# An attention and mixture-of-experts block on one core: three q/k group loads moved behind the last projection store, and a group's loads reordered over the two partition halves

## The chip, the core and the metric

The kernel runs on one core of a Trainium2 chip. The metric is the device time of one execution in microseconds. Five engines work beside each other: TensorE (PE; PEld is its weight load), VectorE (DVE), ScalarE (ACT), GpSimd (POOL) and SyncE (SP), which issues every DMA of this kernel on one hardware queue.

## What is computed

```python
x = x + attn(layernorm(x))     # x: 4 x 1024 x 128, 16 heads of 8, causal softmax
x = x + ffn(layernorm(x))      # 8 experts of 64, top 2 by router, plus a shared expert of 128
# attn: q, k, v = projections of the normalised x
scores = einsum('bhqk,bhsk->bhqs', q, k) * scale        # masked above the diagonal
attn_out = einsum('bhqs,bhsk->bhqk', softmax(scores), v)
return einsum('hdv,bhsv->bsd', o_w, attn_out)
```

## The kernel before

Every engine has a program of its own, written out by hand, and semaphores join them. Three stages follow each other.

**Projections.** The 4096 tokens are worked in 8 chunks of 512, called c0 to c7 here; two chunks make a batch of 1024 tokens. For each chunk DVE and POOL normalise the tokens (`xn`), PE turns them and multiplies them by the three weights, ACT copies q and k from PSUM as a rounded high part into `qk_split`, DVE puts the rest beside it, and ACT copies v. SP then stores q and k of the chunk to DRAM (`store_parts`, tensors `q_parts` and `k_parts`, 512 KB each). `qk_split` has two slots, so ACT may only write chunk c when the stores of chunk c-2 have landed (`split_stored`). Between the chunks, POOL clears the fixed rows of `q_ext` and `k_ext` (`set_fixed_rows`).

**Attention.** The 16 heads are worked in 4 groups of 4 heads per batch. `load_group` brings q and k of a group back from DRAM into `q_ext` and `k_ext`, with the heads' rows on partitions 0 to 31 and 64 to 95: 8 DMAs of 128 KB for one group, each into 16 partitions of one half. A group's scores are computed twice: once to find the row maxima (PE into PSUM, DVE reduces, 20 "max units"), and once shifted by the maxima (PE, then ACT's exp, then PE's product with v). The maxima of group n+1 are found while group n's exponentials run. Ahead of the first group stands the **lead**: 26 max units (6 early ones and all 20 of group 0, the last 6 of the 26 on group 1), without exponentials beside them. The lead ends when the maxima of group 0 have gone through DRAM back into `q_ext` as rows (`load_max`: `m_rows`), which the first shifted scores need.

**Experts.** The output projection, the second layernorm, the router and the experts, again by chunks of 512 tokens.

SP's program sets the order of the DMAs. In it, the loads of group 0 stood behind the store of c2, those of group 1 behind the store of c3, and those of groups 2 and 3 behind the store of c7; `load_max` of group 0 follows them. PE's lead begins when q and k of all chunks are split (`rest_ready`), and when groups 0 and 1 are loaded:

```python
            pe.wait_ge(rest_ready, 4 + 2 * NC)
            pe.wait_ge(v_psum_free, 2 + NC)
            pe.wait_ge(fixed_set, 2 * PAIR)
            pe.wait_ge(qk_loaded[0], LOADS * 16)
            pe.wait_ge(qk_loaded[1], LOADS * 16)
            for number, u in enumerate(LEAD_UNITS):
```

Of ACT's projection step, the wait that the prediction speaks of is this one:

```python
                a.wait_ge(qkv_ready, c + 1)
                a.wait_ge(split_stored[par], (1 + i) * STORES * 16)
```

Of the kernel before, what the change touches and what calls it, by code (L numbers as in the profile page):

```python
# [26 lines left out]
B, S, D = 4, 1024, 128  # L27
# [16 lines left out]
HG = 4  # L44
G = H // HG
NG = B * G
HW = P // HG
PARTS = 2
PAIR = 2
ROWS = P // PAIR  # L50
# [5 lines left out]
LOADS = 2 * PARTS * PAIR  # L56
# [7 lines left out]
CPB = S // CH  # L64


def block_kernel(nc, x, wq, wk, wv, wo, router, eg, eu, ed, sg, su, sd, out):
    with ExitStack() as ctx:
# [3 lines left out]
        def sem(name):  # L72
            return ctx.enter_context(nc.semaphore(name))
# [123 lines left out]
        qk_loaded = [sem(f"qk_loaded{g}") for g in range(G)]  # L197
# [61 lines left out]
        def off(t, part, *pairs):  # L259
            lo = (part - 1) * BANK  # L260
            return ("off", t, pairs, part, lo, min(lo + BANK, t * P))

        def diag(t):
            return ("diag", t)
# [4 lines left out]
        EARLY_UNITS = [off(3, 1, 0), off(1, 1, 0, 1), off(3, 1, 1), diag(2), diag(0), off(2, 1, 0, 1)]  # L269
# [6 lines left out]
        LEAD_N = len(LEAD_UNITS)  # L276
# [70 lines left out]
        def _(sp):  # L347
# [23 lines left out]


            def load_group(b, g):
                for r in range(PAIR):
                    heads, tokens, base = slice(g * HG + r, (g + 1) * HG, PAIR), bass.ds(b * S, S), r * ROWS
                    for p in range(PARTS):
                        sp.dma_start(q_ext[base + p:base + KS:PARTS, g, :, :].bitcast(F32),
                                     q_parts[:, :, heads, tokens].rearrange("a i h n -> (a i) h n")) \
                            .then_inc(qk_loaded[g], 16)
                        sp.dma_start(k_ext[base + p * PARTS * DK:base + (p + 1) * PARTS * DK, g, :, :].bitcast(F32),  # L380
                                     k_parts[heads, :, :, tokens].rearrange("h i c n -> (i c) h n")) \
                            .then_inc(qk_loaded[g], 16)
# [40 lines left out]
            def store_parts(c, par):  # L423

                for w, to in ((0, q_parts.rearrange("a i h n -> (i h) a n")), (1, k_parts.rearrange("h i c n -> (h i) c n"))):
                    sp.wait_ge(rest_ready, 4 + 2 * c + w + 1)
                    sp.dma_start(to[:, :, bass.ds(c * CH, CH)], qk_split[:, par, w, :, :].bitcast(F32)).then_inc(split_stored[par], 16)
# [4 lines left out]
                sp.wait_ge(split_stored[par], 2 * STORES * 16)  # L432
            for c in range(CPB, NC):
                store_parts(c, c % 2)
                if c - CPB < 2:
                    load_group(0, c - CPB)
            for g in range(2, G):
                load_group(0, g)
            for par in range(2):
                sp.wait_ge(split_stored[par], (1 + NC // 2) * STORES * 16)  # L440
# [3 lines left out]
            def stage2(b, last):  # L444
                if last:
                    load_l(0, B - 1)
                for g in range(G):
                    n = b * G + g
                    if last and g == G - 2:
                        store_linv(0, B - 1, 1)  # L450
                        load_ol(0, 0, 0)
                        load_ol(1, 0, 1)
                    if not (last and g == G - 1):
                        sp.wait_ge(max_taken, LEAD_N + n * UNITS + (LATE if last and g == G - 2 else TURN) + 1)
                        load_max((g + 1) % G, n + 1)
                    else:
                        sp.wait_ge(a_ready, 1)
                        load_ol(2, 1, 0)
                    sp.wait_ge(scores_ready, (n + 1) * EXPS)
                    if not last:  # L460
                        load_group(b + 1, g)
                    sp.wait_ge(o_copied, 2 + 2 * n + 2)
                    store_o(b, g)
# [13 lines left out]
            with sp.Fori(0, (NC - 4) // 2) as i:  # L477
                for half in range(2):
                    c = i * 2 + half
# [248 lines left out]
        def _(pe):  # L728
# [48 lines left out]
            def turn_max(slot, turn_slot, turned):  # L777

                to = (2 + PAIR * slot) * BANK + TURN_COL
                pe.wait_ge(max_step, turned)  # L780
                return nc.tensor.transpose(ps[0:HG * ST, to:to + P],  # L781
                                           max_all[:, turn_slot, :, :].rearrange("p r c -> p (r c)"), ident[:])

            def max_unit(u, slot, g):

                if u[0] == "off":
                    _, t, pairs, _, lo, hi = u
                    for at, s in enumerate(pairs):
                        mm = score_pair(slot, at * (hi - lo), KMAX, (q_ext, t), (k_ext, lo, hi), g, s)
                    return mm  # L790
                for s in range(HG // PAIR):
                    for t in (u[1], u[1] + 1):
                        col = (s * 2 + t - u[1]) * P
                        score_pair(slot, col, KMAX, (q_ext, t), (k_ext, t * P, (t + 1) * P), g, s, start=col == 0)
                for r in range(PAIR):
                    mm = nc.tensor.matmul(slot_banks(slot, CH)[:, r, :], identb[:],  # L796
                                          causal[:].rearrange("p c n -> p (c n)"), start=False, stop=True,
                                          skip_group_check=True)
                return mm
# [29 lines left out]
            pe.wait_ge(v_psum_free, 2 + NC)  # L829
            pe.wait_ge(fixed_set, 2 * PAIR)  # L830
            pe.wait_ge(qk_loaded[0], LOADS * 16)
            pe.wait_ge(qk_loaded[1], LOADS * 16)
            for number, u in enumerate(LEAD_UNITS):
                slot = number % SLOTS
                if number >= SLOTS:
                    pe.wait_ge(max_taken, number - SLOTS + 1)
                mm = max_unit(u, slot, 0 if number < LEAD_N - len(EARLY_UNITS) else 1)
                if number == LEAD_TURN:
                    mm = turn_max(slot, 0, 1)
                mm.then_inc(max_scores, 1)  # L840
# [85 lines left out]
            for _, which, _ in CARRIED:  # L926
                value_piece(NG - 1, G - 1, *which)
# [73 lines left out]
        def _(v):  # L1001
# [63 lines left out]
            def take_max(u, slot, mslot):  # L1065

                if u[0] == "diag":
                    to = max_parts[:, mslot, 0, :, :].rearrange("p r (s t) -> p r s t", t=ST)[:, :, :, u[1]:u[1] + 2]
                    scores = slot_banks(slot, CH).rearrange("p r (c n) -> p r c n", n=P)
                else:  # L1070
                    _, t, pairs, part, lo, hi = u
                    to = max_parts[:, mslot, part, :, :].rearrange("p r (s t) -> p r s t", t=ST)[:, :, pairs[0]:pairs[-1] + 1, t]
                    scores = slot_banks(slot, len(pairs) * (hi - lo)).rearrange("p r (s n) -> p r s n", n=hi - lo)
                return nc.vector.tensor_reduce(to, scores, axis=AX.X, op=ALU.max)  # L1074
# [200 lines left out]
```

## Time and profile before

| | us |
|---|---|
| median of 3 runs | 674.36 |
| lowest and highest of them | 673.98, 676.43 |
| the profiled execution: its own time | 676.2 |
| its span, first to last instruction | 674.5 |

The profile shows one execution. Times in it are counted from the span's start; 1.7 us of the execution's own time lie outside the span. "A <- B" behind an idle time says that A's engine stood still until B was done.

### The profile page before, as it was taken

How to read it: one execution, taken by the hardware profiler on the slowest of the kernel's cores; microseconds unless marked ns; L12 is line 12 of the kernel's file. 1: busy time of each engine (PE TensorE's matmuls, PEld its weight loads, DVE VectorE, ACT ScalarE, POOL GpSimd, SP SyncE). 2: the span in 40 equal slices, each digit the busy share in tenths (PEclk: the TensorE clock that was granted, in tenths of full speed). 3: DMA queues.
4: the chain of work that ended last, by engine and by line, in shares of the span. 5: the costliest groups of instructions: out<-in, count | busy, mean ns of one | idle time of the engine just before them, and what ended most of it. 6: DMA issues, size and time to landing. Idle time of an engine off the chain costs nothing.

```text
span 674.5 us, 13552 instructions
## 1 busy us (share of the span) xinstructions
PE 609.6 (90%) x4436; PEld 309.2 (46%) x4436; DVE 505.8 (75%) x768; ACT 383.6 (57%) x469; POOL 173.4 (26%) x344
## 2 busy tenths in 40 slices
PE   4846889999999799999989999799987799999997
PEld 2523434444444244444434444344433366666664
DVE  6947968888888578888868888688862277777774
ACT  2511046777776467777657776567776544444441
POOL 4387112231222113213212132122224211111110
PEclk9975559999999699999989999899999999999999
DMA  8799200440421204133040340400051003111001
GB/s 199 235 223 260 35 1 7 71 74 8 73 57 23 68 10 74 26 51 76 7 73 23 54 76 6 84 4 11 11 164 41 9 5 110 47 47 47 16 17 32
DMA packets 32516, 41.32 MB, mean 61 GB/s; under 512 B 6352, under 2 KB 21584, under 8 KB 32400
## 3 DMA queue, kind: packets, MB, share of 16 engines
q1 hardware_dynamic: 32464, 40.59, 26.5%
q8 instruction: 37, 0.61, 0.4%
q14 instruction: 15, 0.12, 0.1%
HBM read 25.10 MB, written 15.47 MB: 60 GB/s over the span
## 4 chain that ended last, share of the span: by engine, by line
PE 74%; DVE 10%; issue 5%; ACT 4%; DMA 4%; POOL 1%; SPq 1%; DVEq 0%; POOLq 0%; ACTq 0%
PE ps L773 30%; PE ps L812 21%; DVE max_parts L1074 7%; PE ps L952 5%; PE ps L954 5%; PE ps L964 5%; PE ps L796 4%; ACT probs_long L682 3%; DMA k_parts<-qk_split 3%; PE ps L850 1%; PE ps L946 1%; PE ps L866 1%; DVE qk_split L1033 1%; PE ps L859 1%; PE ps L781 1%
## 5 line engine op out<-in xcount | busy, mean ns | idle before, releaser
L1074 DVE TENSOR_REDUCE max_parts<-ps 128x2 f32<-128x1024 f32 (+4 forms) x320 | 350.7, 1116 | 76.0 <-PE ps L773 61.6
L682 ACT ACTIVATE probs_long<-ps 128x1024 f32<-128x1024 f32 (+2 forms) x288 | 269.1, 953 | 160.1 <-PE ps L773 158.9
L773 PE MATMUL ps<-k_ext,q_ext 62*128 62x128 f32 (+3 forms) x1152 | 156.6, 345 | 23.5 <-DVE qk_split L1033 7.1
L773 PE MATMUL ps<-q_ext,k_ext 64*128 64x512 f32 (+3 forms) x768 | 152.1, 423 | 11.8 <-DVE max_parts L1074 7.8
L584 POOL TENSOR_SCALAR_AFFINE_SELECT probs_long<-probs_long 128x256 f32<-128x256 f32 x192 | 76.7, 406 | 330.2 <-ACT probs_long L682 330.1
L812 PE MATMUL ps<-probs_long,v_ext 128*32 128x512 f32 (+3 forms) x1280 | 151.9, 547 | 0.0
L773 PEld LDWEIGHTS ps<-k_ext,q_ext 62*128 62x128 f32 x1152 | 101.1, 201 | 89.3 <-ACT probs_long L682 31.9
L773 PEld LDWEIGHTS ps<-q_ext,k_ext 64*128 64x128 f32 x768 | 69.1, 190 | 141.2 <-DVE max_parts L1074 78.5
L707 ACT ACTIVATE silu<-ps 128x512 f32<-128x512 f32 x40 | 23.9, 597 | 53.9 <-PE ps L954 53.8
L964 PEld LDWEIGHTS ps<-down_w,act 128*128 128x128 f32 x320 | 40.4, 192 | 8.5 <-issue 7.7
L964 PE MATMUL ps<-down_w,act 128*128 128x128 f32 x320 | 42.7, 276 | 0.1
L952 PE MATMUL ps<-xn_t,gate_w 128*128 128x512 f32 x80 | 42.4, 613 | 0.0
L954 PE MATMUL ps<-xn_t,up_w 128*128 128x512 f32 x80 | 41.7, 603 | 0.0
L812 PEld LDWEIGHTS ps<-probs_long,v_ext 128*32 128x32 f32 x1280 | 25.5, 109 | 35.0 <-issue 22.6
L796 PE MATMUL ps<-causal,identb 128*128 128x512 bf16 x128 | 41.3, 406 | 0.0
L682 ACT ACTIVATE probs_short<-ps 128x1024 f32<-128x1024 f32 (+1 forms) x32 | 26.0, 812 | 10.7 <-PE ps L773 9.1
L584 POOL TENSOR_SCALAR_AFFINE_SELECT probs_short<-probs_short 128x256 f32<-128x256 f32 x64 | 24.8, 409 | 25.6 <-ACT probs_short L682 25.6
L1206 DVE TENSOR_TENSOR gated<-silu,ps 128x512 f32<-128x512 f32 x32 | 22.0, 686 | 5.2 <-ACT silu L707 5.2
L1209 DVE TENSOR_TENSOR act<-gated,ps 128x512 f32<-128x512 f32 x32 | 22.0, 688 | 3.6 <-PE ps L946 0.5
L954 PEld LDWEIGHTS ps<-xn_t,up_w 128*128 128x128 f32 x80 | 15.5, 194 | 19.7 <-issue 19.7
L632 ACT ACTIVATE qk_split<-ps 128x512 fp32r<-128x512 f32 x16 | 8.7, 595 | 27.2 <-DMA k_parts<-qk_split 16.9
L652 ACT ACTIVATE o_sb<-ps 128x512 f32<-128x512 f32 x32 | 19.2, 599 | 1.8 <-PE ps L812 1.8
(92 smaller groups left out, 406.7 us busy)
## 6 DMA issues: line engine op xcount, KB each, us to landing
q_ext<-q_parts SPq DMA_DIRECT2D x64, 128.0 KB, 4.1
k_ext<-k_parts SPq DMA_DIRECT2D x64, 128.0 KB, 4.3
q_parts<-qk_split SPq DMA_DIRECT2D x8, 512.0 KB, 2.8
k_parts<-qk_split SPq DMA_DIRECT2D x8, 512.0 KB, 3.9
x_all<-L_attn_X SPq DMA_DIRECT2D x8, 256.0 KB, 4.2
o_dram<-o_sb SPq DMA_DIRECT2D x64, 32.0 KB
o_in<-o_dram SPq DMA_DIRECT2D x8, 256.0 KB, 3.1
linv_in<-linv_dram SPq DMA_DIRECT2D x8, 256.0 KB, 3.7
```

The lines of the kernel that those rows point to most:

```text
L584: nc.gpsimd.affine_select(out=diag, in_=diag, compare_op=ALU.is_ge, fill=0.0, base=0, pattern=[[0, PAIR], [1, P]], channel_multiplier=-1). ...
L682: nc.scalar.activation(heads.rearrange("p (s r) n -> p r s n", r=PAIR), slot_banks(slot, len(pairs) * (hi - lo)) .rearrange("p r (s n) -> ...
L707: nc.scalar.activation(silu[:, (par + j) % 2, :], bank(GATE_BANK[(par + j) % 2]), ACT.Silu) \
L773: mm = nc.tensor.matmul(ps[:, to:to + hi - lo], left_of[rows, g, s, left_at * P:(left_at + 1) * P], right_of[rows, g, s, lo:hi], start=sta ...
L796: mm = nc.tensor.matmul(slot_banks(slot, CH)[:, r, :], identb[:], causal[:].rearrange("p c n -> p (c n)"), start=False, stop=True, skip_gr ...
L812: mm = nc.tensor.matmul(ps[h * HW:(h + 1) * HW, lo:hi], v_ext[:, g % 2, k, h, :], probs(k, h, lo, hi), start=k == 0, stop=k == (LOWER if l ...
L952: nc.tensor.matmul(bank(GATE_BANK[slot]), gate_w[:, j * P:(j + 1) * P], xn2_t[:, par, :], start=True, stop=True)
L954: nc.tensor.matmul(bank(UP_BANK[slot]), up_w[:, j * P:(j + 1) * P], xn2_t[:, par, :], start=True, stop=True).then_inc(gate_ready, 1)
L964: mm = nc.tensor.matmul(ps[:, to:to + P], act[:, j, t * P:(t + 1) * P], down_w[:, j, :], start=j == 0 and t == 0, stop=j == FT - 1, skip_g ...
L1074: return nc.vector.tensor_reduce(to, scores, axis=AX.X, op=ALU.max)
L1206: nc.vector.tensor_tensor(gated[:, slot, :], silu[:, slot, :], up, ALU.mult).then_inc(gate_up_free, 1)
L1209: nc.vector.tensor_tensor(act[:, j, :], gated[:, slot, :], bank(COEF_BANK), ALU.mult) \
```

## The change

SP now issues only group 0's loads among the projection stores (behind the store of c2). The loads of groups 1, 2 and 3 follow the store of c7. Inside a group the two loops are exchanged: for each part `p`, the q load of the lower half, the q load of the upper half, then the two k loads, where before the four loads of one half preceded the four of the other. PE waits for group 1 in the lead only at the first unit that reads it. `load_group` is also the function that loads the groups of the later batches, in the loop over batches; there only its inner order changes.

```diff
             def load_group(b, g):
-                for r in range(PAIR):
-                    heads, tokens, base = slice(g * HG + r, (g + 1) * HG, PAIR), bass.ds(b * S, S), r * ROWS
-                    for p in range(PARTS):
+                tokens = bass.ds(b * S, S)
+                for p in range(PARTS):
+                    for r in range(PAIR):
+                        heads, base = slice(g * HG + r, (g + 1) * HG, PAIR), r * ROWS
                         sp.dma_start(q_ext[base + p:base + KS:PARTS, g, :, :].bitcast(F32),
                                      q_parts[:, :, heads, tokens].rearrange("a i h n -> (a i) h n")) \
                             .then_inc(qk_loaded[g], 16)
+                    for r in range(PAIR):
+                        heads, base = slice(g * HG + r, (g + 1) * HG, PAIR), r * ROWS
                         sp.dma_start(k_ext[base + p * PARTS * DK:base + (p + 1) * PARTS * DK, g, :, :].bitcast(F32),
...
             for c in range(CPB, NC):
                 store_parts(c, c % 2)
-                if c - CPB < 2:
-                    load_group(0, c - CPB)
-            for g in range(2, G):
+                if c == CPB:
+                    load_group(0, 0)
+            for g in range(1, G):
                 load_group(0, g)
...
             pe.wait_ge(qk_loaded[0], LOADS * 16)
-            pe.wait_ge(qk_loaded[1], LOADS * 16)
             for number, u in enumerate(LEAD_UNITS):
+                if number == LEAD_N - len(EARLY_UNITS):
+                    pe.wait_ge(qk_loaded[1], LOADS * 16)
                 slot = number % SLOTS
```

On SP, before the change, from the two stores of c3 (L427) to the two of c4, the rows read:

```order
L427 DMA q_parts<-qk_split 128x2x512
L427 DMA k_parts<-qk_split 256x1x512
L377 DMA q_ext<-q_parts 16x2x1024
L380 DMA k_ext<-k_parts 16x2x1024
L377 DMA q_ext<-q_parts 16x2x1024
L380 DMA k_ext<-k_parts 16x2x1024
L377 DMA q_ext<-q_parts 16x2x1024
L380 DMA k_ext<-k_parts 16x2x1024
L377 DMA q_ext<-q_parts 16x2x1024
L380 DMA k_ext<-k_parts 16x2x1024
L427 DMA q_parts<-qk_split 128x2x512
L427 DMA k_parts<-qk_split 256x1x512
```

With the change, from the stores of c3 (L430 now) on, the same queue reads as follows, up to the first half of group 1's loads:

```order
L430 DMA q_parts<-qk_split 128x2x512
L430 DMA k_parts<-qk_split 256x1x512
L430 DMA q_parts<-qk_split 128x2x512
L430 DMA k_parts<-qk_split 256x1x512
L430 DMA q_parts<-qk_split 128x2x512
L430 DMA k_parts<-qk_split 256x1x512
L430 DMA q_parts<-qk_split 128x2x512
L430 DMA k_parts<-qk_split 256x1x512
L430 DMA q_parts<-qk_split 128x2x512
L430 DMA k_parts<-qk_split 256x1x512
L378 DMA q_ext<-q_parts 16x2x1024 x2
L383 DMA k_ext<-k_parts 16x2x1024 x2
```

The eight loads of group 1 have moved from between c3 and c4 to behind c7, ahead of the 16 loads of groups 2 and 3.

On PE, the lead's first unit (before, with its waits) stands behind the turn of `wo_order`, and its first matmul waits for both groups:

```order
L764 MATMUL ps<-ident,wo_order 128x128 [waits wo_ordered]
L773 MATMUL ps<-k_ext,q_ext 128x384 [waits qk_loaded0,fixed_set,qk_loaded1,v_psum_free,rest_ready]
L773 MATMUL ps<-k_ext,q_ext 128x384
L773 MATMUL ps<-k_ext,q_ext 128x128 x4
L773 MATMUL ps<-k_ext,q_ext 128x384 x2
```

With the change the wait for group 1 stands at the lead's 21st unit, the second L776 group of these rows, just ahead of the turn of the joined maxima (L784):

```order
L776 MATMUL ps<-k_ext,q_ext 128x128 x7
L799 MATMUL ps<-causal,identb 128x512 x2
L776 MATMUL ps<-k_ext,q_ext 128x384 [waits max_taken,qk_loaded1]
L776 MATMUL ps<-k_ext,q_ext 128x384
L776 MATMUL ps<-k_ext,q_ext 128x128 [waits max_taken]
L776 MATMUL ps<-k_ext,q_ext 128x128 x3
L784 MATMUL ps<-ident,max_all 32x128 [waits max_step]
```

PE's instructions themselves, and their order, are the same; one wait has moved by 20 units.

## Rows read from the trace of the kernel before

**Rows 1.** The page: the span, and TensorE's granted clock in 40 slices.
```profile
span 674.5 us, 13552 instructions
...
PEclk9975559999999699999989999899999999999999
```

**Rows 2.** Chain of work that ended last, 18 to 56 us: start us, us, what.
```profile
32.95 7.11 DMA k_parts<-qk_split
40.14 0.61 ACT qk_split L632
...
42.09 11.21 DMA k_parts<-qk_split
53.38 0.61 ACT qk_split L632
...
55.35 0.68 PE ps L773
```

**Rows 3.** SP's issues in order of time: start us, us of issuing, line, transfer.
```profile
39.11 0.42 SPq L427 DMA_DIRECT2D q_parts<-qk_split  x1
...
55.91 0.64 SPq L377 DMA_DIRECT2D q_ext<-q_parts  x1
...
67.00 0.32 SPq L380 DMA_DIRECT2D k_ext<-k_parts  x1
80.81 0.31 SPq L386 DMA_DIRECT2D m_rows<-neg_max  x1
82.28 0.57 SPq L391 DMA_DIRECT2D q_ext<-m_rows  x2
```

**Rows 4.** DVE and PE in order of time, normalising c7 and projecting c6, c7.
```profile
33.37 7.19 DVE L1026 TENSOR_SCALAR xn<-x_all,mv,rstd 128x128 f32<-128x128 f32 x4
...
40.62 1.12 PE L740 MATMUL ps<-ident,xn 128*128 128x128 f32 x4 [6.44 <-DVE xn L1026]
...
41.53 3.09 PE L750 MATMUL ps<-xn_t,w_t 128*128 128x512 f32 x4
...
45.35 1.88 PE L750 MATMUL ps<-xn_t,w_t 128*128 128x512 f32 x4
...
47.07 1.05 PE L752 MATMUL ps<-w_t,xn_t 128*128 128x128 f32 x8
```

**Rows 5.** Stretches: length, busy us by engine, clock, DMA share, GB/s (last number).
```profile
40.20:47.00 6.80, 6.38 (x20) 3.77 (x21) 1.66 (x4) 2.11 (x4) 6.68 (x3) 0.72 1.03 118
47.00:50.80 3.80, 1.23 (x10) 0.92 (x8) 0.00 (x0) 0.00 (x0) 0.58 (x1) 1.00 1.02 374
...
59.00:71.20 12.20, 10.18 (x41) 4.64 (x40) 11.12 (x10) 0.00 (x0) 10.60 (x4) 0.50 0.95 156
```

**Rows 6.** The last store of `k_parts` (issued at 55.33): issue to landing.
```profile
DMA to landing us min/median/max: 3.8/3.8/3.8
```

**Rows 7.** DVE's groups of instructions in 55.3 to 86.3 us: count | busy, mean ns | idle.
```profile
L1074 DVE TENSOR_REDUCE max_parts<-ps 128x2 f32<-128x1024 f32 (+4 forms) x26 | 26.9, 1095 | 3.4 <-PE ps L796 2.5 <-PE ps L773 0.9
```

**Rows 8.** In order of time: PE's first shifted scores, ACT's first exponentials of groups 0, 1, 2.
```profile
86.81 0.63 PE L773 MATMUL ps<-q_ext,k_ext 64*128 64x512 f32 x2
...
87.54 1.02 ACT L682 ACTIVATE probs_long<-ps 128x1024 f32<-128x1024 f32 x1 [32.42 <-PE ps L773]
...
117.82 1.02 ACT L682 ACTIVATE probs_long<-ps 128x1024 f32<-128x1024 f32 x1 [0.84 <-PE ps L773]
...
144.26 1.02 ACT L682 ACTIVATE probs_long<-ps 128x1024 f32<-128x1024 f32 x1 [0.90 <-PE ps L773]
```

**Rows 9.** Stretches around three idle times of PE; columns as in rows 5.
```profile
51.00:55.30 4.30, 0.00 (x0) 0.00 (x0) 2.58 (x4) 3.21 (x7) 0.18 (x1) 0.50 0.83 322
...
504.00:505.00 1.00, 0.00 (x0) 0.00 (x0) 0.00 (x0) 1.00 (x2) 0.35 (x1) 1.00 0.00 0
519.40:521.60 2.20, 0.00 (x2) 0.00 (x0) 2.20 (x4) 0.70 (x2) 1.87 (x3) 1.00 0.01 2
...
522.00:523.00 1.00, 1.00 (x6) 0.67 (x6) 0.00 (x0) 0.00 (x0) 0.00 (x0) 0.50 0.00 0
```

## The prediction, made before the result was known

> **What bounds the kernel now.** I read the page first. TensorE's granted clock is near full except in slices 3 to 6 of the 40 (7555: 34 to 101 us, mostly half) and in a few single slices later [rows 1]; the change works at the start of that stretch. So I took the chain of work that ended last there, in order of time [rows 2]. The reader should see two DMAs in it: a store of `k_parts` issued at 32.95 that takes 7.11 us, and one issued at 42.09 that takes 11.21 us. The first is c3's, and ACT's copy of c5 waits for it (40.14); the second is c5's, and ACT's copy of c7 waits for it (53.38). From that copy to the lead's first matmul at 55.35 it is 1.97 us: one copy, DVE's two splits, PE. So today the lead starts when c5's store has landed.
>
> Then SP's issues show why that store is late [rows 3]. c4's store is only issued at 39.11, behind group 1's eight issues, and c5's, issued at 42.09 [rows 2], has c4's and all of group 1 ahead of it in the one queue. The stretches price these [rows 5]: while group 1 moved (40.2 to 47.0) the queue carried 118 GB/s, while c4's store moved (47.0 to 50.8) 374 GB/s, and while groups 2 and 3 moved (59.0 to 71.2) 156 GB/s, each at a DMA share of about 1. A store of a chunk (2 x 512 KB, 1.05 MB) is so worth 2.8 us of the queue, a group's loads (8 x 128 KB, the same bytes) 6.7 us at 156 and 8.9 us at 118.
>
> **Moving group 1 out of the projections.** c3's store keeps its place behind group 0 and lands at 40.06, as now. c4's is issued right behind it (where group 1's first load stood) and lands 2.8 us later, at 42.9. c5's is issued at 42.09 as now, since it waits for DVE's split of c5, which waits for c3's landing; it lands 2.8 us after c4's or 3.8 us after issue [rows 6], at 45.9 at the latest.
>
> What is late next is PE. c7 is normalised by four DVE instructions that take 7.19 us, to 40.56; PE turns it at 40.62, projects c6 from 41.53 and c7 from 45.35, and the last of c7's matmuls ends at 47.07 + 1.05 = 48.12 [rows 4]. None of this waits for a store that moves (c6 needs c4's split, c7 needs c5's, and both are done by 42.09, when c5's store is issued), so it stays. ACT's copy of c7 can then start at 48.12, 2.2 us after c5's store. c6's copy and split come before it: c4's store (42.9) is down before c6's matmuls end, as c7's begin at 45.35, and c6's copies and splits need no more than the same 1.97 us, to about 47.4. So the lead starts at 48.12 + 1.97 = 50.09 instead of 55.35: **5.26 us earlier**.
>
> Bounds of this term. Above, none: with every store instantaneous PE still ends at 48.12. Below: a store behind a group took 7.11 us; if c5's took that too it would land at 49.2, 1.1 us after PE, and the term were 4.2. PE itself projected c6 at half clock (3.09 us for four matmuls) and c7 at full (1.88 us) [rows 4]; all at half would cost 1.2 us, and the term were 4.0. I take 5.26, as the row stands.
>
> **The loads, now in one block of 24.** Behind c7's store (issued at 55.33, now at 50.07, landed 3.8 us later at 53.9) stand 24 x 128 KB = 3.15 MB. PE now asks for group 1 at the 21st of the lead's 26 units; the lead takes 31.5 us to the first shifted scores (55.35 to 86.81 [rows 2, 8]), so that is about 24 us in, near 74. At 156 GB/s group 1 is there at 60.6, at 118 GB/s at 62.8. Free, with 11 us to spare. SP needs 16 issues from 55.91 to 67.3 today [rows 3], so 24 take 17 us, from 50.7 to 67.8, and it is free for `load_max`, which it issues at 80.81 today, 75.55 then. That small store goes into the same queue behind the loads, and here is the tight place: at 156 GB/s the loads end at 53.9 + 20.2 = 74.1, 1.5 us before it. After it, m_rows goes out in 1.47 us (80.81 to 82.28); the way back is 0.57 us of issuing and, as an estimate from the way out, 1.47 again: 3.5 us in all, to 84.3, and the first shifted scores start at 86.81, so 2.5 us more are spare. Cost 0 at 156 GB/s. At 118 GB/s the loads end at 80.6, the rows are there at 84.1 against 81.55, and 2.5 us of the gain go back. I take 156, since these are the same loads, after the same store, as in the row.
>
> **The exchanged loops.** The trace has no load in that order. It moves the same 8 DMAs of the same size, so SP's issuing is as before. If alternating halves moves faster, the loads end sooner, which nothing waits for: c3's store would land before 40.06, but PE's turn of c7 still waits for DVE's 40.56. If it moves slower, the place above is hit. In the later batches a group's loads are issued more than a group's 26.4 us [rows 8] ahead of use, and 6.7 or 8.9 us lie well inside that. Cost 0. The Trainium skill ("DMA: Bandwidth & Descriptors", section "Rules for kernel authors") says of two transfers to disjoint partition halves that they serialize, and advises against it; by that rule the rate stays what the rows show and this half of the change is worth nothing. No row here has such a pair; the sum stands by either.
>
> **The lead.** 26 units, 26.9 of the 31.5 us DVE's reductions [rows 7]; none is changed. Cost 0.
>
> **Sum.** 676.2 (the profiled execution) - 5.26 = 670.9. The runs' median, 674.36, lies 1.8 us below that execution; the same step from it gives **669.1**, which I predict.
>
> **Rivals.** *Smaller or no gain.* The loads of three groups in a row go at 118 GB/s, as group 1's did: 674.36 - 2.8 = 671.6. For it: that rate is in the trace. Against it: the two groups that followed a last store, as all three do now, went at 156. The change could also do nothing, if c5's store were held by its own size and not by group 1: 674.4. Against it: 374 GB/s while c4's moved.
>
> *Slower.* The exchanged order makes the loads slow. Place: m_rows behind 24 loads, with the first shifted scores waiting at 81.55. The rows arrive at 53.9 + 3.15 MB / rate + 3.5. At 107 GB/s they are 5.26 us late and the gain is gone; below 96 GB/s the kernel is over 3.4 us slower. At 90 GB/s they are 10.8 us late: 674.36 + 5.5 = 679.9. For it: loads of 16 partitions already move at less than half of a store's rate, so where they land matters. Against it: the slowest stretch in the trace, 118 GB/s, is still above the point.
>
> *Faster than forecast.* Today PE stands from 48.12 to 55.35, the clock is at half by 51.0 [rows 9], and the lead and the start of group 0 run at half, until near 100 [rows 1]. With the change PE stands for only about 2 us. If the clock held, the lead could come down at most to DVE's 26.9 us from 31.5, and group 0 from 117.82 - 87.54 = 30.28 to the next group's 26.44 [rows 8]: up to 8.4 us more, 660.7. Against it: elsewhere PE stood for 2.2 us (519.4 to 521.6), the clock was at half right behind it, and only a stand of 1.0 us (504 to 505) left it full [rows 9]; and at full clock PE would wait for DVE in most of the lead. The Trainium skill ("TensorE: Matmul & The Clock Gate", section "HAM oscillation — how this bites in real kernels") blames DMA waits between bursts of matmuls for lost clock. By that rule the shortened wait might keep it, which is this rival's time; the rows on the 2.2 us stand speak against it.
>
> **How the numbers follow.** Forecast 0.71, smaller gain 0.13, no effect 0.04, slower 0.05, clock kept 0.07. The forecast's own range: 4.0 to 5.26 us of gain, up to 0.6 more if the lead's first units still run at full clock, and about 1 us on both sides, as the shown runs lie 2.5 us apart: 667.5 to 671.4. The range for 8 in 10 leaves out the clock rival below and the slower and the no-effect rivals above, and takes in the 118 GB/s bound: 666.8 to 672.3. Half a percent, 3.4 us, is about what a measurement of this kernel tells from no change. Faster by more: nearly all of the forecast, under half of the smaller gain, and the clock rival, 0.78. Within: 0.17. Slower: 0.05.
>
> **What the changed profile would show.** c4's store issued by 34 and c5's landed before 47; ACT's copy of c7 released by PE's matmul and not by a DMA; the lead's first matmul near 50.1; group 1's loads issued from about 51, and no wait of PE for them; m_rows issued near 75.5 and the first shifted scores near 81.5, released by DVE's last maxima. From there all should be as before, 5.3 us earlier. It is wrong if ACT still waits for `k_parts` at c7, if the first shifted scores wait for m_rows, or if the clock is full in the lead.

## The result, and the profile after

The changed kernel takes **671.72 us** (median of 15 runs, 669.74 to 674.90), the kernel before beside it 674.85 (15 runs, 672.54 to 678.15): ratio 0.9959 [0.9940, 0.9979], which is 2.8 us less [1.4, 4.0] (the two medians lie 3.1 apart). The forecast was 669.1, from a step of 5.26 us. The direction held and so did the wide range (666.8 to 672.3); the forecast's own range, 667.5 to 671.4, was missed by 0.3, and the step came out little more than half as large. The forecast had given 0.78 to a gain of over 3.4 us; what came lies in the part to which it gave 0.17. The profiled execution took 671.5.

The page of the changed kernel, to be held against [rows 1]: the span, and the granted clock in 40 slices.

```profile
span 669.8 us, 13495 instructions
...
PEclk9975569999999799999999999899999999999999
```

The half-clock slices are still there (7556), so the lead and group 0 run as slowly as before. What has changed is what ends ahead of the lead. This is the chain of work that ended last, 30 to 58 us (start us, us, what), which answers to [rows 2]:

```profile
34.03 7.20 DVE xn L1030 x4
...
41.28 1.12 PE ps L743 x4
42.39 3.41 PE ps L753 x4
45.81 1.22 PE ps L755 x8
47.03 1.72 PE ps L753 x4
48.75 0.91 PE ps L755 x8
49.68 0.61 ACT qk_split L635
50.31 1.30 DVE qk_split L1037 x2
...
51.65 0.47 PE ps L776 x2
```

There is no DMA in it any more. Where a store of `k_parts` stood for 7.11 and then 11.21 us, DVE now normalises c7, PE turns it and projects c6 and c7, ACT copies, DVE splits, and the lead begins. SP's issues in order of time (start us, us of issuing, line, transfer), to be held against [rows 3]:

```profile
34.66 1.23 SPq L430 DMA_DIRECT2D k_parts<-qk_split  x1
...
42.44 0.55 SPq L430 DMA_DIRECT2D k_parts<-qk_split  x1
...
52.21 1.66 SPq L378 DMA_DIRECT2D q_ext<-q_parts  x2
...
66.06 1.36 SPq L383 DMA_DIRECT2D k_ext<-k_parts  x2
76.88 0.31 SPq L389 DMA_DIRECT2D m_rows<-neg_max  x1
78.34 0.57 SPq L394 DMA_DIRECT2D q_ext<-m_rows  x2
```

The first two rows are the `k_parts` stores of c4 and c5, which now follow each other without a group's loads between them. From issue to landing c5's two stores took (the row that answers to [rows 6], for the issues at 41.84 and 42.44):

```profile
DMA to landing us min/median/max: 2.7/3.1/3.4
```

The 24 loads are issued from 52.21 to 67.4 and PE waits for none of them; `m_rows` goes out 1.5 us ahead of its way back, as before. The first shifted scores of PE (64 rows of `q_ext` and `k_ext`; the line of 62 rows ahead of them is a max unit) and ACT's first exponentials of groups 0, 1 and 2, for [rows 8]:

```profile
82.28 0.79 PE L776 MATMUL ps<-k_ext,q_ext 62*128 62x512 f32 x2 [1.73 <-DVE max_parts L1078]
82.88 0.63 PE L776 MATMUL ps<-q_ext,k_ext 64*128 64x512 f32 x2
```
```profile
83.61 1.02 ACT L685 ACTIVATE probs_long<-ps 128x1024 f32<-128x1024 f32 x1 [32.19 <-PE ps L776]
...
113.69 1.94 ACT L685 ACTIVATE probs_long<-ps 128x1024 f32<-128x1024 f32 x2 [0.84 <-PE ps L776]
...
140.15 1.94 ACT L685 ACTIVATE probs_long<-ps 128x1024 f32<-128x1024 f32 x2 [0.90 <-PE ps L776]
```

Ahead of the shifted scores PE waited for DVE's maxima, not for m_rows. Group 0 takes 30.08 us, group 1 26.46 (30.28 and 26.44 before).

The two profiles did not start alike: c7's normalisation began at 33.37 before [rows 4] and at 34.03 after. Behind that mark, which nothing here touches, the lead began 21.98 us before (55.35) and 17.62 us after (51.65). That is 4.4 us, and the runs show 2.8. The experiments look for the rest.

### The profile page after: what moved, and what is told of

The parts are those of the page before. It is cut to its first block, busy times and chain, and to the rows that moved or that the text cites. A ratio compares the mean times of both kernels' runs of the same rounds, so it can differ in the third digit from the quotient of the medians.

```text
span 669.8 us, 13495 instructions
## 1 busy us (share of the span) xinstructions
PE 600.0 (90%) x4378; PEld 308.6 (46%) x4436; DVE 505.8 (76%) x768; ACT 383.4 (57%) x469; POOL 173.5 (26%) x344
## 4 chain that ended last, share of the span: by engine, by line
PE 76%; DVE 11%; issue 6%; ACT 4%; DMA 1%; POOL 1%; SPq 1%; DVEq 0%; POOLq 0%; ACTq 0%
PE ps L776 30%; PE ps L815 21%; DVE max_parts L1078 7%; PE ps L956 5%; PE ps L958 5%; PE ps L968 5%; PE ps L799 3%; ACT probs_long L685 3%; DVE xn L1030 1%; PE ps L854 1%; PE ps L870 1%; PE ps L753 1%; PE ps L950 1%; PE ps L863 1%; DVE qk_split L1037 1%
## 5 line engine op out<-in xcount | busy, mean ns | idle before, releaser
L776 PE MATMUL ps<-k_ext,q_ext 62*128 62x128 f32 (+3 forms) x1152 | 155.3, 342 | 19.0 <-issue 6.9
L776 PE MATMUL ps<-q_ext,k_ext 64*128 64x512 f32 (+3 forms) x768 | 151.6, 422 | 11.7 <-DVE max_parts L1078 8.3
L776 PEld LDWEIGHTS ps<-k_ext,q_ext 62*128 62x128 f32 x1152 | 100.4, 199 | 83.4 <-ACT probs_long L685 30.8
L776 PEld LDWEIGHTS ps<-q_ext,k_ext 64*128 64x128 f32 x768 | 68.7, 190 | 142.1 <-DVE max_parts L1078 79.8
L815 PEld LDWEIGHTS ps<-probs_long,v_ext 128*32 128x32 f32 x1280 | 25.5, 109 | 34.8 <-issue 22.3
L799 PE MATMUL ps<-causal,identb 128*128 128x512 bf16 x82 | 30.6, 411 | 7.6 <-issue 7.3
```

Source lines behind the costliest of these rows:

```text
L776: mm = nc.tensor.matmul(ps[:, to:to + hi - lo], left_of[rows, g, s, left_at * P:(left_at + 1) * P], right_of[rows, g, s, lo:hi], start=sta ...
L815: mm = nc.tensor.matmul(ps[h * HW:(h + 1) * HW, lo:hi], v_ext[:, g % 2, k, h, :], probs(k, h, lo, hi), start=k == 0, stop=k == (LOWER if l ...
```

## The experiments

All times are medians. The lead's start is given in us behind c7's normalisation; the expectations count it from the third chunk's statistics, which lie 21.4 us earlier in each of these profiles (so their 43.35 is 21.98 here). The forecast in this measure was 50.09 - 33.37 = 16.72.

### The two halves of the change apart

Only the move (the loops of `load_group` in their old order):

```
 def load_group(b, g):
-    for p in range(PARTS):
-        for r in range(PAIR): ...
+    for r in range(PAIR):
+        for p in range(PARTS): ...
```

> The changed kernel with the loads of a group in their old inner order: the move alone. Theory (the clock): the move gave all of the gain, and what is missing of the 5.26 us was lost on PE, whose projection of c6 and c7 is now on the path and runs at half clock for a part that differs from run to run. Then this kernel takes the same as the changed one, 671.7 within 0.7 us, with the lead's first matmul at 50 to 52 us. Rival (the order): alternating the halves costs what is missing, about 2 us, somewhere in the 16 groups. Then this kernel takes about 669.5.

672.10 us (12 runs), ratio 0.9962 [0.9937, 0.9986]. Only the exchanged loops (`load_group` of the changed kernel in the kernel before):

> The kernel before with only the exchanged loops in a group's loads. The clock theory: same as the kernel before, 674.9 within 0.7 us, since nothing waits for these loads but the stores behind group 1, which could land up to 1 us earlier if alternating moves more GB/s than 156 (187 were seen in the changed kernel). The order rival: about 2 us slower than before.

671.39 us (12 runs), ratio 0.9949 [0.9922, 0.9977]: the half that the forecast priced at 0 gains as much by itself as the whole. Its chain shows how (start us, us, what):

```profile
34.30 7.20 DVE xn L1029 x4
41.50 1.20 DVE qk_split L1036 x2
42.71 7.66 DMA k_parts<-qk_split
...
50.45 0.61 ACT qk_split L635
...
52.43 0.70 PE ps L776 x2
```

c5's store is still behind group 1, and lands 7.66 us after issue instead of 11.21: the lead begins 18.13 us behind the mark. The loads ahead of it pass faster. In the changed kernel the rate can be seen too, in the lead, where the same 24 loads lie in the queue: first the changed kernel, then the move alone, 56 to 68 us (columns as in [rows 5]: the last number is GB/s).

```profile
56.00:68.00 12.00, 9.97 (x40) 4.52 (x38) 11.21 (x11) 0.00 (x0) 9.96 (x3) 0.50 1.04 187
```
```profile
56.00:68.00 12.00, 9.70 (x38) 4.32 (x36) 11.30 (x11) 0.00 (x0) 9.30 (x3) 0.50 0.98 159
```

187 against 159 GB/s at a like DMA share. The other profiles bear this out: over the same stretch the seven further ones with this block of 24 in the exchanged order have 170 to 187, and the other one with the block in the old order has 156. The Trainium skill ("DMA: Bandwidth & Descriptors", section "Rules for kernel authors") has two transfers to disjoint partition halves serialize and not be worth the trouble; by that rule the two rates would be equal, and these rows do not agree with it.

### Keeping PE busy ahead of c6

26 matmuls on constants into a bank that is not in use fill the time in which PE stands for c7's normalisation:

```
+            keep_busy(26)
             project(NC - 2, 0, False)
             project(NC - 1, 1, True)
```

> The changed kernel with 26 more matmuls on PE (bf16, 512 columns, into a PSUM bank that is free then, results unused) while it waits for c7's normalised tokens. Theory (the clock): PE no longer stands before c7's turn, the clock stays full from 34 to 47 us, c7's last matmul ends near 46.5 instead of 49.6, ACT's copy of c7 starts near 46.5 (c5's store is down at 45.9), the lead at about 48.5; time 668.7, 3 us below the changed kernel. Rival (given back later): the lead starts 2 to 3 us earlier, and the time stays within 1 us of the changed kernel's 671.7, since the loss lies in the groups behind the lead. Rival (DVE): PE's turn of c7 at 41 is the only thing that counts, and the lead starts at 51 as before.

669.20 us (7 runs), ratio 0.9909 [0.9876, 0.9942], below the changed kernel's 0.9959. c7's last matmul ends 13.1 us behind the mark instead of 15.6, and the lead begins at 15.75. So PE's clock there does cost time in the changed kernel; how much, the written-out run below tells better.

### GpSimd's memsets behind c7's normalisation

```
-            pool.wait_ge(rstd_ready, NC)
+            pool.wait_ge(xn_ready, NC * TPC)
             set_fixed_rows(0)
```

> The changed kernel with GpSimd's clearing of the first fixed rows held until c7 is normalised (one semaphore wait more on GpSimd). If the 7.2 us of the four DVE instructions come from the two GpSimd memsets beside them, they take 1.1 us here, PE turns c7 at about 35 instead of 41, and what binds next is c3's store (landed at 40): c5's copy, its split (42), c7's matmuls (to 45 at full or 47 at half clock); the memsets then end near 49 and the lead starts at 49 to 49.5, about 2 us earlier than in the changed profile's 51.65: 670. If the 7.2 us have another cause, the xn instructions stay at 7 us, the lead starts after 55 because the memsets are late, and the time is 675 or more.

669.82 us (12 runs), ratio 0.9921 [0.9894, 0.9948]. First GpSimd's first memsets in the changed kernel, then the chain of this one:

```profile
33.97 3.50 POOL L533 MEMSET q_ext<- 32x4096 f32 x1
37.53 3.54 POOL L533 MEMSET k_ext<- 32x4096 f32 x1
```
```profile
34.53 1.13 DVE xn L1030 x4
35.66 0.05 issue
35.70 3.51 POOL q_ext L533
...
46.39 3.52 POOL k_ext L533
...
50.15 0.70 PE ps L776 x2
```

The four normalising instructions take 1.13 us instead of 7.20 once no memset runs beside them: the 7.2 us are the two memsets of 3.5 us, the first of which began just ahead of them. The Trainium skill ("SBUF — State Buffer", section "Who interferes with whom") describes the port pair that the two engines share as a lock held for a whole instruction, and the loser as blocked, not slowed; the rows agree, since DVE's four end just as the two memsets do. The lead begins at 15.62, but the chain now runs over the memsets themselves, the last of which ends at 49.91: one wait was exchanged for another, 2 us earlier.

### Idle matmuls through the lead

```
+            keep_busy(6)
             pe.wait_ge(rest_ready, 4 + 2 * NC)
 ...
+                if u[0] == "off":
+                    keep_busy(2)
```

These are added to the 26 ahead of c6.

> The changed kernel with 26 idle matmuls ahead of c6's projection, as in the run that kept the clock full there, and 6 more ahead of the lead and 2 behind each of its off-diagonal units (all into an unused bank). If the lead's half clock comes from PE standing while VectorE takes maxima: the clock stays full in the lead and in group 0, the lead takes 27 to 29 us instead of 30.8 and group 0 26.4 instead of 30, and the kernel comes to 661 to 665 us. If the clock falls whatever idle matmuls run, or if they stand in the way of the scores: 669 us or more, as without them.

672.82 us (12 runs, 670.48 to 677.67), ratio 0.9974 [0.9949, 0.9998]: no better than the changed kernel, although the lead begins at 15.66 and the first exponential at 78.90 instead of 83.61 (45.4 instead of 49.6 us behind the mark). What was gained there was lost again further on. The stretches from a group's first exponential to the next group's show where. In the changed kernel group 1, and the group in which the loop over batches turns for the first time (columns as in [rows 5]; the second number is the length, the third PE's busy time, the first behind the brackets the clock):

```profile
113.69:140.15 26.46, 25.44 (x224) 11.74 (x225) 22.68 (x24) 19.32 (x23) 6.75 (x18) 1.00 0.23 49
193.02:224.56 31.54, 26.92 (x224) 12.40 (x227) 22.69 (x24) 19.31 (x22) 6.72 (x18) 0.94 0.31 67
```

With the idle matmuls, the groups of the first two turns:

```profile
187.86:221.16 33.30, 28.13 (x227) 12.39 (x227) 22.70 (x24) 19.33 (x23) 6.77 (x18) 0.91 0.32 71
...
302.09:335.49 33.40, 27.55 (x227) 12.25 (x227) 22.69 (x24) 19.32 (x22) 6.76 (x18) 0.93 0.34 71
```

At such a turn PE stands. In the changed kernel, PE in order of time:

```profile
217.51 0.44 PE L776 MATMUL ps<-q_ext,k_ext 64*128 64x128 f32 x4
221.56 0.79 PE L776 MATMUL ps<-k_ext,q_ext 62*128 62x512 f32 x2 [3.61 <-issue]
```

It waits 3.61 us for nothing that the trace shows, and behind it the clock is at half for a while. One thing lies in that stand: a transfer of 16 KB on the DMA queue named `instruction`. Such transfers are fewer where the loop is written out (next section). That queue's row on the page (count, MB, share of 16 engines), in the kernel before and in its written-out form:

```profile
q8 instruction: 37, 0.61, 0.4%
```
```profile
q8 instruction: 32, 0.52, 0.4%
```

This fits a fetch of instructions at the jump back, but which engine waits for it no run shows. The groups at the first two turns and the ones behind them took, above four steady groups of 26.6 us, 12.8 us in the profile before, 10.4 in the changed kernel's, 8.5 with the exchange alone and 18.1 here. These differences are as large as the effects under test. So the next kernels have the loop over batches written out.

### The loop over batches written out

On each of the five engines:

```
-            with pe.Fori(0, B - 1) as b:
+            for b in range(B - 1):
```

The kernel before, the changed one, and the two halves apart:

> The kernel before with the loop over batches written out on all five engines, so that PE's stand of 3.5 to 4.7 us at each turn of that loop, and the half clock of 3.4 to 13.7 us behind it, should go if the loop's turn makes them. Either theory: 10 to 25 us faster than the kernel before (three turns of about 5 us, and the half clock behind each at up to half of its stretch), provided that the straight code brings no waits of its own. It is the base for the next run.

> The changed kernel, written out likewise, against the base of the run before. Theory A (the lead comes 4 to 5 us earlier and what the medians lack is lost at the loop's turns, where the clock falls for a stretch that differs from run to run): with no turns the difference to the written-out kernel before is the whole 4 to 5 us. Theory B (the gain is only about 3 us, since the profile of before was not a typical execution and the projections' half clock takes the rest): it stays 2.5 to 3.5 us. Theory C (the loads in the middle of the lead cost something later in the attention): also about 3 us, and the tail behind the first exponential is then longer than the base's by over 1 us.

> The loads of groups 1 to 3 moved, the loops of load_group in the old order, and the loop over batches written out, where runs spread little. If the move alone brings what the change brings: as the written-out changed kernel, 661 to 662 us, against 663.55 for the written-out kernel before. If the alternation is half of it: about 662.5.

> The loops of load_group exchanged, nothing moved, and the loop over batches written out. If the exchange by itself is worth what its looped run showed (the stores of c4 and c5 wait less, since the loads ahead of them pass faster): 661.5 to 662.5 us. If that gain came from luck at the loop's turns: 663.5, as the written-out kernel before.

| written out | runs, us | median | ratio to the looped kernel before, run beside it |
|---|---|---|---|
| before | 662.64 to 664.94 (5) | 663.55 | 0.9826 [0.9806, 0.9846] |
| changed | 659.19 to 661.98 (5) | 661.42 | 0.9785 [0.9763, 0.9808] |
| move alone | 659.53 to 661.47 (6) | 660.52 | 0.9791 [0.9757, 0.9826] |
| exchange alone | 659.62 to 661.31 (6) | 660.79 | 0.9790 [0.9756, 0.9824] |

The looped kernel before took 675.42 beside the first two and 674.11 beside the last two, so a difference of about 1 us between the two pairs tells nothing.

The same group as above in the written-out changed kernel:

```profile
192.83:219.43 26.60, 26.05 (x227) 11.64 (x225) 22.68 (x23) 19.32 (x22) 6.76 (x18) 1.00 0.21 49
```

It takes no more than any other, and the kernel before is 11.9 us shorter for it (ratio 0.9826). The changed kernel is 2.1 us below it here by the medians and 2.8 by the ratios, not 4 to 5: nothing of a larger gain had been lost at the turns, and theory A falls. Theory C falls too, as the stretch behind the first exponential is only 0.5 us longer (575.7 against 575.2). Theory B fits, though 2.1 lies just under its 2.5. Each half by itself is worth about as much as both (3.0 and 2.8 us by the medians, 2.4 each by the ratios), so they do not add: either one takes c5's store far enough out of the way. The lead's start confirms the size: 19.98 us behind the mark in the written-out kernel before, 17.35 in the changed one, 16.95 with the move alone and 18.03 with the exchange alone. The exchange also reorders the loads of the later batches, but its gain lies ahead of them: behind the first exponential its profile takes 575.1 us, like the kernel before.

### The kernel before, profiled twice more

> The kernel before once more, unchanged, for a second profile. Theory B (the term of 5.26 came from one execution in which c5's store took long behind the loads): the store of c5 here lands some 8 to 10 us behind its issue, not 11.2, and the lead begins 41 to 42.5 us behind the third chunk's statistics, not 43.35. Theory A (the 5.26 are there in every execution and are lost later): again 11 us and 43.3.

> The kernel before a third time, for a third profile, with the same expectations as the second: 8 to 10 us from issue to landing of c5's store by theory B, about 11 by theory A. If the three differ by more than 1 us, the store's time behind the loads is a matter of the single execution.

One run each, 674.42 and 674.87 us. The chains of the two profiles (start us, us, what):

```profile
33.96 7.20 DVE xn L1026 x4
...
42.49 9.92 DMA k_parts<-qk_split
```
```profile
33.44 7.19 DVE xn L1026 x4
...
41.96 10.01 DMA k_parts<-qk_split
```

And the stretch from 40 to 44 us, in which group 1 moves (its last load lands at 45 us or later in all of them; up to 47 us c4's store would mix in), in the first profile of the kernel before, in these two, and with the exchange alone:

```profile
40.00:44.00 4.00, 3.38 (x7) 1.92 (x8) 1.85 (x4) 2.17 (x4) 3.94 (x2) 0.51 1.04 120
```
```profile
40.00:44.00 4.00, 2.79 (x7) 1.76 (x8) 2.44 (x4) 2.17 (x4) 3.94 (x2) 0.50 1.08 141
```
```profile
40.00:44.00 4.00, 3.31 (x7) 1.91 (x8) 1.92 (x4) 2.17 (x4) 3.94 (x2) 0.50 1.07 140
```
```profile
40.00:44.00 4.00, 2.45 (x6) 1.58 (x7) 2.69 (x4) 2.11 (x4) 3.94 (x2) 0.50 1.05 179
```

With the same issues in the same order the queue moved 120, 141 and 140 GB/s, and 143 in the written-out kernel, whose store of c5 took 9.52 us. The profile from which the term was taken had the slowest loads of the four. In the other two looped ones the lead begins 20.50 and 20.58 us behind the mark, not 21.98. The exchanged order stands apart from all of them, with 179 GB/s (181 written out) and a store of 7.66 us (7.57).

### What the clock is worth

The 26 idle matmuls, written out:

> The changed kernel with the 26 idle matmuls ahead of c6's projection and the loop over batches written out. If the half clock in which PE projects c6 and c7 is a real part of the missing gain: the lead begins 1 to 2 us earlier than in the written-out changed kernel (at about 37 us behind the third chunk's statistics instead of 38.74), and the time is 659.4 to 660.4 instead of 661.42. If the stores of c5 set the lead anyway: 661 to 662.

658.76 us (6 runs, 656.81 to 659.60), 2.7 below the written-out changed kernel by the medians, but 1.1 by the ratios to the looped kernel before run beside each (0.9769 [0.9741, 0.9796] and 0.9785). The two profiles differ by 3.1 us from the mark to the end of group 0, but this kernel's is the fastest of its six runs, so the size is known only to 1 or 2 us. The stretch in which PE projects c6, in the written-out changed kernel and in this one (the bracket behind PE's busy time is the number of matmuls):

```profile
41.20:46.20 5.00, 5.00 (x16) 2.94 (x16) 0.92 (x2) 0.60 (x1) 4.94 (x2) 0.57 0.54 210
```
```profile
41.20:46.20 5.00, 5.00 (x25) 3.09 (x24) 1.91 (x4) 2.17 (x4) 4.94 (x2) 1.00 0.56 211
```

At full clock PE does 25 matmuls in 5 us instead of 16. The lead begins at 15.66 instead of 17.35, and its chain has c5's store in it again, issued at 41.85 and landed 5.20 us later: with PE out of the way the store is the next bound.

The idle matmuls through the lead, written out, and then 8 more behind the lead and 3 behind each of the first two shifted scores:

> The run before, with the loop over batches written out. The two should add, since one acts in the first 115 us and the other at the three turns behind it: the written-out changed kernel's time less what the idle matmuls bring. If most of what they bring is lost at the turns, it shows here and not in the looped one.

> The written-out kernel with idle matmuls through the lead, with 8 more behind the lead's last unit and 3 behind each of the first two shifted scores, where PE still stood for 0.2 to 1.5 us at a time before the clock fell at 80.2. If standing is what lets it fall there: no half clock ahead of 110 us, group 0 takes about 27 us instead of 29.0, and the time is 654 to 655.5 instead of 656.57. If the matmuls stand in the way of the first scores: 657 or more.

656.57 us (5 runs, 654.80 to 658.04) and **653.68 us** (6 runs, 653.41 to 654.02). The second is the fastest kernel here: ratio to the kernel before 0.9691 [0.9664, 0.9718], 20.9 us less. Its lead and group 0 from the first exponential on:

```profile
49.27:78.50 29.23, 27.45 (x160) 11.49 (x165) 27.31 (x29) 0.00 (x0) 14.20 (x5) 1.00 0.74 147
79.19:106.74 27.55, 26.10 (x214) 11.82 (x215) 23.41 (x24) 19.15 (x21) 6.65 (x17) 1.00 0.02 5
```

and the same two in the changed kernel:

```profile
51.65:82.88 31.23, 24.72 (x114) 13.41 (x117) 27.44 (x29) 0.00 (x0) 14.20 (x5) 0.53 0.66 140
83.61:113.69 30.08, 28.76 (x208) 12.42 (x209) 23.20 (x24) 19.25 (x21) 6.63 (x17) 0.82 0.02 4
```

The clock stays at its upper level throughout. Without the last few idle matmuls PE had stood for 0.2 to 1.5 us at a time between 76 and 81 us, and the clock fell at 80.2 for 6.8 us; group 0 then took 29.0 us.

## Why the prediction was right, and where it was wrong

**What bound the kernel**: right. c5's store, late behind group 1's loads, held ACT's copy of c7. Out of their way, the copy waits for PE.

**The stores**: right. c4's went out from 33.96 on (forecast: by 34), c5's landed at about 45.8 (forecast: 45.9 at the latest). The reason given for c5's time of issue was not what held it, though: c5's split waited for DVE, which normalised c7 until 41.23, and not for c3's store, on which ACT's copy of c5 began at 39.70. That the two came out alike is luck.

**The size of the term**: wrong; 5.26 us forecast, 2.9 measured from the typical execution before (20.54, the mean of the second and third profiles) to the profile after (17.62). Two steps made it too large. As all parts are differences of the same starts, they must add up to the 5.26; what they rest on is three profiles of the kernel before and one of the changed kernel:

- *"the same step from it gives 669.1"*. The step was worked out in one execution and taken off the median whole, although that execution lay 1.8 us above the median. It had the 118 GB/s loads of [rows 5] and the store of 11.21 us; two more profiles have 141 and 140 GB/s (40 to 44 us, 120 in the first) and 9.92 and 10.01 us. 21.98 - 20.54 = 1.44 us of the 5.26 belonged to that execution alone.
- *"None of this waits for a store that moves ..., so it stays"*, of PE's projections. They waited for nothing new, but their time is not fixed, because the clock falls while PE stands for c7's normalisation and comes back at a moment that differs from profile to profile (about 10.6 us behind the mark in [rows 4]'s profile, 12.4 in the changed kernel's). c7's last matmul ended 14.75 us behind the mark in [rows 4], 15.61 in the changed kernel, 14.7 with the move alone, and 15.4 and 15.9 in the other two profiles before, where the store hid it. The lead began at 17.62 instead of 16.72, 0.90 later; with the move alone, where PE ended as early as in the row, it began at 16.73. The lower bound named this (all of it at half clock costs 1.2 us), but the row that was taken lay at the lucky end.

1.44 + 0.90 + 2.92 = 5.26. The runs with the clock kept full ahead of c6 bear out that the second part is real time: 2.7 us off the written-out changed kernel by the medians. That is more than the 0.9, since c6 and c7 then run at full clock throughout (the lead begins 1.7 us earlier) and the lead and group 0 start at full clock too (31.1 and 29.4 us instead of 31.9 and 30.0).

The measured time, 671.72, is what the rival of a smaller gain named (671.6), but by luck: its mechanism, loads at 118 GB/s that hold up m_rows, did not come about.

**The exchanged loops at 0**: half right. In the changed kernel nothing waits for the loads, and the move alone is as fast. But the rate did not stay at the forecast's 156 (187 against 159 GB/s in the same stretch), and without the move the faster loads alone are worth what the whole change is. The forecast's own rows had c5's store behind these loads; it did not ask what they would give without the move.

**Loads, m_rows and the tight place**: right. 24 loads were issued from 52.2 to 67.4 (forecast 50.7 to 67.8), PE did not wait for group 1, and m_rows left 25.2 us after the lead's start (76.88 - 51.65) as it had before (80.81 - 55.35 = 25.5). The slower rival did not come about.

**The clock in the lead**: right to set that rival low: the lead ran at 0.53. The clock was still at its upper level when the lead began, 1.9 us of standing behind it, and fell at about 53.6. Whether that stand brought it down or PE's waits for maxima within the lead (5.0 us in ten), no run separates, as the idle matmuls fill both. The rival's price was sound, though. With idle matmuls the clock does hold, and the lead's 29.2 and group 0's 27.55 us against 31.2 and 30.08 are 4.5 of the 8.4 us that it named as the most.

**The rest of the kernel "as before"**: right in the written-out kernels, where the stretch behind the first exponential is equal within 0.5 us (575.2 and 575.7). In the looped ones single profiles differ by several us there, which was no effect of the change.

Open is why group 1's loads moved at 120 GB/s in one execution and at 140 to 143 in the others, and what PE waits for at a turn of its loop.

## What to carry to other kernels

When a wait is taken off the path, the gain ends at whatever comes next, and that has its own spread: price the next bound at its slow end, and a DMA's wait from several executions, not from the one that was profiled. A change that lets a store pass is worth no more together with a second change that does the same. Before testing effects of 2 us in a kernel with a loop, look at what the loop's turns cost in each profile.

## What the runs showed of the hardware

- Loads of 16-partition pieces that alternate between the two halves of the partitions move faster through the one queue than the same loads half by half: 170 to 187 against 156 and 159 GB/s in the block of 24, 179 and 181 against 120 to 143 for group 1 between the stores.
- Two GpSimd memsets of 32 x 4096 f32 held up four DVE instructions of 128 x 128 f32 for 7.2 us in all, instead of 1.1.
- PE stood 3.6 us at a turn of the loop over batches, with half clock behind it; written out, the kernel before gained 11.9 us, with 32 instead of 37 transfers of 16 KB on the `instruction` queue.
- Matmuls that compute nothing of use, where PE would have stood, held the clock at its upper level from c6's projection through group 0 and made the written-out kernel 7.7 us faster by the medians (661.42 to 653.68), 6.3 by the ratios to the looped kernel before (0.9785 to 0.9691).
